# Gated cross-attention block: all inputs in one packed array, with constants and second bias loaded apart

**Profiler page.** How to read it: one execution, slowest core, us unless ns; L and a number is a source line. 1 busy time by engine, 2 the same in 40 slices (tenths; PEclk the granted TensorE clock), 3 DMA queues, 4 the chain that set the end, 5 groups by cost and what they waited for, 6 DMA issues and landing times.

```text
span 57.6 us, 1109 instructions
## 1 busy us (share of the span) xinstructions
PE 52.6 (91%) x351; PEld 45.5 (79%) x351; DVE 40.8 (71%) x96; ACT 33.6 (58%) x69; POOL 28.0 (49%) x59
## 2 busy tenths in 40 slices
PE   4999999978799978999999999999999999999910
PEld 1334776747678848998999999999999999999900
DVE  0074819398999399997789999996992996931130
ACT  4300460899689989696699999946548814000000
POOL 4037089578889895889970009999200000000000
DMA  0799999999930000000000000020002022023102
GB/s 0 188 272 341 413 366 378 388 412 465 381 131 0 0 0 23 0 0 0 0 6 0 0 0 11 0 91 0 0 0 91 0 91 91 0 91 97 65 32 91
DMA packets 3463, 6.50 MB, mean 113 GB/s; under 512 B 385, under 2 KB 1793, under 8 KB 3201
## 3 DMA queue, kind: packets, MB, share of 16 engines
q1 hardware_dynamic: 3456, 6.43, 30.8%
HBM read 5.38 MB, written 1.05 MB: 112 GB/s over the span
## 4 chain that ended last, share of the span: by engine, by line
PE 69%; POOL 11%; issue 10%; DVE 3%; ACT 2%; POOLq 0%; DVEq 0%
PE bank L610 27%; PE bank L595 25%; PE bank L616 8%; PE bank L545 3%; PE bank L557 3%; PE bank L572 3%; POOL rstd L209 2%; POOL q_sb L226 2%; POOL z_sb L232 2%; POOL rstd L220 1%; DVE stats L409 1%; ACT probs L297 1%; DVE z_sb L452 1%; DVE ctx_sum L398 1%; POOL var L215 1%
## 5 line engine op out<-in xcount | busy, mean ns | idle before, releaser
L595 PE MATMUL bank<-zT_hi,t 128*128 128x256 f32 x64 | 16.1, 291 | 0.0
L610 PE MATMUL bank<-t,act_hi 128*128 128x256 f32 x64 | 15.6, 284 | 0.0
L610 PE MATMUL bank<-t,act_lo 128*128 128x256 f32 x64 | 15.5, 283 | 0.0
L595 PE MATMUL bank<-zT_lo,t 128*128 128x256 f32 x64 | 15.5, 280 | 0.0
L322 ACT ACTIVATE bank<-bank,small_sb 128x256 f32<-128x256 f32 x32 | 12.8, 464 | 4.2 <-PE bank L595 3.8
L595 PEld LDWEIGHTS bank<-zT_hi,t 128*128 128x128 f32 x64 | 12.1, 188 | 0.2 <-DVE zT_lo L431 0.2
L610 PEld LDWEIGHTS bank<-t,act_lo 128*128 128x128 f32 x64 | 12.2, 191 | 0.0
L610 PEld LDWEIGHTS bank<-t,act_hi 128*128 128x128 f32 x64 | 12.2, 191 | 0.0
L595 PEld LDWEIGHTS bank<-zT_lo,t 128*128 128x128 f32 x64 | 12.1, 189 | 0.1
L446 DVE TENSOR_TENSOR act_lo<-bank,act_hi 128x512 fp32r<-128x512 f32 x16 | 10.5, 680 | 0.6 <-ACT act_hi L327 0.6
L297 ACT ACTIVATE probs<-bank 128x512 f32<-128x512 f32 x8 | 4.8, 598 | 7.5 <-PE bank L545 7.5
(11 more groups left out here) (39 smaller groups left out, 61.4 us busy)
## 6 DMA issues: line engine op xcount, KB each, us to landing
w_sb<-in_w SPq DMA_DIRECT2D x2, 1024.0 KB, 7.7
c_sb<-in_ctx SPq DMA_DIRECT2D x4, 256.0 KB, 5.2
ctxT<-in_ctx_t SPq DMA_DIRECT2D x4, 256.0 KB, 5.4
out_x<-z_sb SPq DMA_DIRECT2D x8, 128.0 KB, 1.7
x_sb<-in_x SPq DMA_DIRECT2D x3, 256.0 KB, 6.5
x_sb<-in_x SPq DMA_DIRECT2D x2, 128.0 KB, 2.2
small_sb<-in_small SPq DMA_DIRECT2D x1, 133.0 KB, 3.8
```

Source lines behind the costliest of these rows:

```text
L595: mm = nc.tensor.matmul(h_ps[u][:, i * PAIR_T:(i + 1) * PAIR_T], t1[:, j0 + i, c, :], part[:, c, k * PAIR_T:(k + 1) * PAIR_T], start=(c == ...
L610: mm = nc.tensor.matmul(o_ps[b % 2][:, 0:N], part[:, u, at:at + D], t2[:, j, :], start=(j == 0 and n == 0), stop=(j == FC - 1 and n == 1))
```

**Starting point.**

| | before |
|---|---|
| time, median of 3 runs | 59.6 us (59.2 to 59.92) |
| time of the profiled execution | 59.43 us |
| its span | 57.6 us |
| granted TensorE clock | 1.0 |
| busy: TensorE (matmul) | 52.6 us, 91% |
| busy: VectorE | 40.8 us, 71% |
| busy: ScalarE | 33.6 us, 58% |
| busy: GpSimd | 28.0 us, 49% |
| HBM read, written | 5.38 MB, 1.05 MB |

**Task.**

```python
def _bit_quant(w):
    scale = jnp.maximum(jnp.mean(jnp.abs(w)), 1e-8)
    return jnp.clip(jnp.round(w / scale), -1.0, 1.0)

def attention(Q, K, V):                       # each (8, 128, 256)
    x = jnp.einsum('bdn,bdm->bnm', Q, K) / sqrt(128)
    return jnp.einsum('bvn,bnm->bvm', V, jax.nn.sigmoid(x))

def ffn(x):                                   # 256 -> 1024 -> 256
    h = jnp.einsum('bsd,fd->bsf', x, _bit_quant(w1)) + b1
    return jnp.einsum('bsf,df->bsd', jax.nn.gelu(h), _bit_quant(w2)) + b2

x = x + tanh(g_xattn) * attention(layernorm(x), ctx, ctx)
out = x + tanh(g_ffn) * ffn(layernorm(x))
```

**Change tried.** The host puts all inputs into one flat array, in the order in which they are loaded, with a contiguous block for each transfer; each load reads its block as a matrix of 128 rows. The first two x transfers, of one batch each, read every second row of 1 KB before, and read a block of their own after. The array `small` (266 columns) becomes two blocks with two buffers, two semaphores and two transfers: `consts` (10 columns: first bias and gates) and `b2` (256 columns). So there are seventeen loads. The order of the other loads stays, and so does the order of the work on all engines. The waits of `z_transposes` and `mean` become arguments with the same values.

```diff
+CONSTS = FC + 2
+PAIR = 2 * N
+PARTS = (("x0", N), ("x1", N), ("ctx0", PAIR), ("x23", PAIR), ("ctx_t0", PAIR), ("ctx1", PAIR),
+         ("ctx_t1", PAIR), ("consts", CONSTS), ("b2", N), ("w1", WCOLS), ("x45", PAIR), ("ctx2", PAIR),
+         ("ctx_t2", PAIR), ("x67", PAIR), ("ctx3", PAIR), ("w2", WCOLS), ("ctx_t3", PAIR))
+def part(name):
+    at = 0
+    for other, width in PARTS:
+        if other == name:
+            return at, P * width
+        at += P * width
+    raise KeyError(name)
...
-        small_sb = sb("small_sb", [P, SMALL])
+        consts_sb = sb("consts_sb", [P, CONSTS])
+        b2_sb = sb("b2_sb", [P, N])
...
+            def load(name, to, done):
+                at, size = part(name)
+                sp.dma_start(to, packed[at:at + size].rearrange("(p w) -> p w", p=P)).then_inc(done, 16)
+
             def load_x(i, a, b):
-                k = a // 2
-                sp.dma_start(x_sb[:, a:b, :], x[k, :, a - 2 * k:b - 2 * k, :]).then_inc(x_in[i], 16)
+                load(("x0", "x1", "x23", "x45", "x67")[i], x_sb[:, a:b, :].rearrange("p b n -> p (b n)"), x_in[i])
...
             load_ct(1)
-            sp.dma_start(small_sb[:, :], small).then_inc(small_in, 16)
-            sp.dma_start(w1_sb[:, :, :, :], w1).then_inc(w_in[0], 16)
+            load("consts", consts_sb[:, :], consts_in)
+            load("b2", b2_sb[:, :], b2_in)
+            load("w1", w_flat[0], w_in[0])
             load_x(3, 4, 6)
...
             def bias(b):
-                pool.wait_ge(small_in, 16)
+                pool.wait_ge(b2_in, 16)
...
             def gate_tanh():
-                act_e.wait_ge(small_in, 16)
+                act_e.wait_ge(consts_in, 16)
```

More of the change, by code:

```diff
@@ L24 @@
 HALF = WCOLS // 2
-SMALL = FC + 2 + N
+CONSTS = FC + 2
[3 more added lines that the diff above has]
+         ("ctx_t2", PAIR), ("x67", PAIR), ("ctx3", PAIR), ("w2", WCOLS), ("ctx_t3", PAIR))
 SM_SCALE = float(D) ** -0.5
@@ L29 @@
 HALF_MEAN = 0.5 / (F * N)
+def part(name):
[5 more added lines that the diff above has]
+    raise KeyError(name)
 def flamingo_gated_block(
     nc: bass.Bass,
[L34 to L39, removed]
+    packed: bass.AP,
     out: bass.AP,
@@ L118, in flamingo_gated_block @@
         warm = nc.const_aps.tensor(1.0, [P, 512], BF16)
-        b1_of = [small_sb[:, j:j + 1] for j in range(FC)]
-        gates = small_sb[:, FC:FC + 2]
-        b2_row = small_sb[:, FC + 2:SMALL]
+        b1_of = [consts_sb[:, j:j + 1] for j in range(FC)]
+        gates = consts_sb[:, FC:CONSTS]
         x_of = [0, 1, 2, 2, 3, 3, 4, 4]
@@ L128, in flamingo_gated_block @@
         w_in = [sem("w1_in"), sem("w2_in")]
-        small_in = sem("small_in")
+        consts_in, b2_in = sem("consts_in"), sem("b2_in")
         ident_zero, ident_one, half_ready, column_ready = (
@@ L159, in _ @@
         def _(sp):
+            def load(name, to, done):
+                at, size = part(name)
+                sp.dma_start(to, packed[at:at + size].rearrange("(p w) -> p w", p=P)).then_inc(done, 16)
             def load_x(i, a, b):
-                k = a // 2
-                sp.dma_start(x_sb[:, a:b, :], x[k, :, a - 2 * k:b - 2 * k, :]).then_inc(x_in[i], 16)
+                load(("x0", "x1", "x23", "x45", "x67")[i], x_sb[:, a:b, :].rearrange("p b n -> p (b n)"), x_in[i])
             def load_c(k):
-                sp.dma_start(c_sb[:, 2 * k:2 * k + 2, :], ctx[k, :, :, :]).then_inc(c_in[k], 16)
+                load(f"ctx{k}", c_sb[:, 2 * k:2 * k + 2, :].rearrange("p b n -> p (b n)"), c_in[k])
             def load_ct(k):
-                sp.dma_start(ctxT[:, 2 * k:2 * k + 2, :, :], ctx_t[k, :, :, :, :]).then_inc(ct_in[k], 16)
+                load(f"ctx_t{k}", ctxT[:, 2 * k:2 * k + 2, :, :].rearrange("p b c d -> p (b c d)"), ct_in[k])
             load_x(0, 0, 1)
@@ L183, in _ @@
             load_c(3)
-            sp.dma_start(w2_sb[:, :, :], w2).then_inc(w_in[1], 16)
+            load("w2", w_flat[1], w_in[1])
             load_ct(3)
@@ L235, in bias @@
             def bias(b):
-                pool.wait_ge(small_in, 16)
+                pool.wait_ge(b2_in, 16)
                 pool.wait_ge(tg_done, 1)
                 pool.wait_ge(ctx_sum_done, b + 1)
-                nc.gpsimd.tensor_scalar(x1b[:, b, :], b2_row, tg[:, 1:2], ctx_sum[:, b:b + 1], ALU.mult,
+                nc.gpsimd.tensor_scalar(x1b[:, b, :], b2_sb[:, :], tg[:, 1:2], ctx_sum[:, b:b + 1], ALU.mult,
                                         ALU.add).then_inc(bias_done, 1)
@@ L559, in pv, with z_transposes @@
                 mm.then_inc(pv_done, 1)
-            def z_transposes(k):
+            def z_transposes(k, freed=None, count=0):
                 pe.wait_ge(ident_one, 1)
@@ L567, in z_transposes @@
                         pe.wait_ge(z_pool, other_rank(Z_ON_VECTOR, b))
-                if k >= 1:
-                    pe.wait_ge(zlo_done, k)
+                if freed is not None:
+                    pe.wait_ge(freed, count)
                 for b in range(2):
@@ L574, in z_transposes, with mean @@
                 mm.then_inc(z_tr, 1)
-            def mean(i):
+            def mean(i, freed=None, count=0):
                 pe.wait_ge(abs_done[i], 2)
-                if i == 1:
-                    pe.wait_ge(sum_done, 1)
+                if freed is not None:
+                    pe.wait_ge(freed, count)
                 mm = nc.tensor.matmul(mean_ps[:, 0:2], ones, row_abs[:, i, :], start=True, stop=True)
@@ L635, in _ @@
             scores(7)
-            z_transposes(1)
+            z_transposes(1, zlo_done, 1)
             pv(6)
@@ L640, in _ @@
             up(2, probs_done, 7)
-            mean(1)
+            mean(1, sum_done, 1)
             up(3)
-            z_transposes(2)
+            z_transposes(2, zlo_done, 2)
             up(4, sum_done, 2)
@@ L653, in _ @@
             up(11, lo_done, 7)
-            z_transposes(3)
+            z_transposes(3, zlo_done, 3)
             down(2, out_done, 1)
@@ L678 @@
     w2 = given["L0_ffn_w2"].T.reshape(FC, P, N).transpose(1, 0, 2)
-    small = np.empty((P, SMALL), np.float32)
-    small[:, 0:FC] = given["L0_ffn_b1"].reshape(FC, P).T
-    small[:, FC:FC + 1] = given["g_xattn"]
-    small[:, FC + 1:FC + 2] = given["g_ffn"]
-    small[:, FC + 2:SMALL] = given["L0_ffn_b2"]
-    laid_out = {"x": x, "ctx": ctx, "ctx_t": ctx_t, "w1": w1, "w2": w2, "small": small}
-    nc = bacc.Bacc("TRN2", target_bir_lowering=False, num_devices=1)
-    arrays, args = {}, []
-    for name, value in laid_out.items():
-        a = np.ascontiguousarray(value)
-        arrays[f"in_{name}"] = a
-        args.append(nc.dram_tensor(f"in_{name}", a.shape, mybir.dt.from_np(a.dtype), kind="ExternalInput").ap())
+    consts = np.empty((P, CONSTS), np.float32)
+    consts[:, 0:FC] = given["L0_ffn_b1"].reshape(FC, P).T
+    consts[:, FC:FC + 1] = given["g_xattn"]
+    consts[:, FC + 1:CONSTS] = given["g_ffn"]
+    b2 = np.broadcast_to(given["L0_ffn_b2"], (P, N))
+    blocks = {"x0": x[0, :, 0], "x1": x[0, :, 1], "consts": consts, "w1": w1, "w2": w2, "b2": b2}
+    for k in range(PAIRS):
+        blocks[f"ctx{k}"], blocks[f"ctx_t{k}"] = ctx[k], ctx_t[k]
+        if k:
+            blocks[f"x{2 * k}{2 * k + 1}"] = x[k]
+    packed = np.concatenate([np.ascontiguousarray(blocks[name]).reshape(-1) for name, _ in PARTS])
+    nc = bacc.Bacc("TRN2", target_bir_lowering=False, num_devices=1)
+    arrays = {"in_packed": packed}
+    args = [nc.dram_tensor("in_packed", packed.shape, mybir.dt.from_np(packed.dtype), kind="ExternalInput").ap()]
     args.append(nc.dram_tensor("out_x", (B, D, N), F32, kind="ExternalOutput").ap())
```

**Effect.** New time over old: 1.011, so slower.

| | before | after |
|---|---|---|
| time, median of 20 runs each | 59.99 us (59.2 to 60.44) | 60.72 us (59.9 to 63.15) |
| ratio | | 1.011, 95% interval 1.0071 to 1.0149: slower, by less than 2% |
| profiled execution, its span | 59.43, 57.6 us | 61.22, 59.4 us; in a second trace 60.08, 58.3 us |
| packets on the load and store queue | 3456 | 3600 |

The account below looks back on a forecast made before the run. Bound: DMA engines for loads; a chain from warm-up matmuls through attention pairs, mainly GpSimd, then TensorE from about 22 us. Sum: 59.6 + 0.2 - 0.05, about 59.8 us, range 59.1 to 60.5; faster 0.24, within 1% 0.48, slower 0.28.

Parts of the forecast that it names:

- The path: GpSimd step taking up statistics of batches 4 and 5: almost no slack, so 0.2 of 0.3 us lateness reaches the end.
- pace: Reads of the loads: packing leaves packet number and size alone; no slowdown term, only possible quickening, 59.0 us.
- the eight added 40-byte packets: Load queue, ahead of first weight and x of batches 4 and 5: 0 to 0.66 us per engine, estimated 0.3.
- A small gain: Gate's tanh on ScalarE: constants land earlier, but tanh follows the second score activation at once, so 0.05 us at most.
- The starting point: Time of the kernel before, from which the forecast sum began: 59.6 us.

**Why the prediction was wrong.**

**The main cause.** The whole stream of loads came more slowly: 351 GB/s between 5 and 11 us in the faster of two traces of the changed kernel and 321 in the other, against 386 before. So x of batches 4 and 5 was taken up 0.68 us later (1.82 in the other), GpSimd took up its statistics 0.68 us later (1.82), and the span grew by 0.7 us (1.8). The two traced executions took 60.08 and 61.22 us, and the median of 20, 60.72, lies between them. The measured ratio is 1.011 (1.0071 to 1.0149). The granted TensorE clock was 1.0 in both traces, as before, so it has no part in this. Why the loads slowed down was not found.

**The path was right.** The prediction said that GpSimd ends its z work and needs the statistics of batches 4 and 5 at the same time, so that a late x goes through to the end. Nine traces with this order of the loads agree; from the GpSimd step that takes up these statistics to the end it is always 44.8 to 45.0 us. In the table, "packed" is one array for all inputs, and "apart" means the constants and the second bias in two transfers:

| kernel of the trace | GB/s, 5 to 11 us | x of batch 4 taken up | GpSimd step | span |
|---|---|---|---|---|
| before | 386 | 11.43 | 12.76 | 57.6 |
| separate arrays, apart | 401 | 11.28 | 12.82 | 57.7 |
| packed, constants and bias in one transfer | 393 | 11.64 | 12.98 | 57.9 |
| packed, apart, later blocks realigned | 390 | 11.52 | 13.01 | 57.9 |
| separate, apart, four more small transfers | 348 | 11.83 | 13.16 | 58.1 |
| changed kernel, second trace | 351 | 12.11 | 13.44 | 58.3 |
| changed kernel, first trace | 321 | 13.25 | 14.58 | 59.4 |
| packed, apart, constants in 520-byte rows | 333 | 13.53 | 14.86 | 59.7 |
| packed, apart, four more small transfers | 307 | 13.78 | 15.11 | 60.1 |

In the five traces where x was taken up at 11.83 us or later, the GpSimd step stood exactly 1.33 us behind it: the statistics of two batches and a hand-over. In the four earlier ones it stood 1.33 to 1.54 us behind, since there GpSimd's own z was level with the statistics or later.

**The step that failed: pace.** The prediction reasoned that most transfers were contiguous blocks already, with packets of the same number and size after, and gave a slower pace of the reads no term. It counted only the eight added 40-byte packets of each DMA engine (nine came), as 0.3 us of lateness, of which 0.2 reach the end. The pace fell by 35 GB/s, which is 0.21 MB over 6 us, or 0.54 us at the old pace. This is not the time of the added packets: between 5 and 11 us the DMA engines were busy for a share of 0.98 in the faster trace and 0.91 in the other, against 1.03 before, and over the whole span of the slower trace all packets together took 281 us, against 284 before. The engines stood idle more, and why is open. The small transfer itself seems cheaper than the 0.3 us: with separate arrays, four more of them ahead of that x moved it by 0.55 us, 0.14 us each. Of the 0.73 us between the medians, 0.15 were forecast.

**A small gain became a loss.** The constants were to arrive earlier and give up to 0.05 us. In the faster trace they landed 4.2 us after their issue instead of 3.8 as part of the larger transfer, and the gate's tanh started at 8.18 us instead of 7.80, in the slower trace at 8.73. In five traces such a load of 5 KB took 3.7 to 4.7 us to land, and in three traces the one of 133 KB in its place 3.8 to 4.0, so the small one was not reliably sooner done. In the chain of waits of before, the tanh leads to GpSimd's z and so to the same GpSimd step. In the changed kernel x was later still (GpSimd waited 0.45 and 1.04 us more for the statistics), so the constants did not set the end there. Where x came early, in the changed kernel with an empty stretch that put its later blocks back to multiples of 128 KB, they did: the step came at 13.01 us instead of 12.76. As an estimate from the end of z in the changed kernel's traces (13.00 and 13.55 us, and 0.07 us more to the step, as in that kernel), the late tanh alone would have put the step at 13.07 and 13.62 us, 0.3 and 0.9 us later than before.

**Small transfers.** The Trainium skill (DMA: Bandwidth & Descriptors, section "Rules for kernel authors") advises to coalesce many small transfers, and says that under 64 KB one pays mostly overhead. The runs agree in direction: 0.14 us for 5 KB, which at 386 GB/s would take 0.013. The Trainium skill (same page, section "Specifications") puts the least size for the full rate at 512 bytes. That rule does not explain the slow pace alone, since a run with constants in rows of 520 bytes still showed 333 GB/s.

**What stays open.** Packing alone, with constants and bias in one transfer, measured 1.0037 (1.0001 to 1.0073); the split alone, with separate arrays, 1.0008 (0.9955 to 1.006); both 1.011. These intervals do not exclude a plain sum, and do not show one. By the medians of all runs packing alone cost 0.33 us, the split alone 0.42, and both 0.73 in one comparison and 1.31 in another, so it is not shown that the loss needs both. With x of batches 4 and 5 moved ahead of the first weight, packed and split took 1.0171 (1.0121 to 1.0222), on few runs and with an unclear verdict, and the kernel before in that order 1.002 (0.9988 to 1.0051). This suggests that the loss does not hang on that one landing alone. The late constants are the likeliest second way, by the estimate above, and a late first weight another, whose first use waited 1.7 to 2.1 us in the three traces with x at 13.25 us or later; the traces in that order are of the fastest runs and do not show which. Why the reads slow down, and why in some executions more than in others, was not found: moving the later blocks back to multiples of 128 KB left runs of 59.71 as well as 61.15 us.

**The starting point.** The sum began at 59.6 us, the median of three runs; over twenty it is 59.99. Of the 0.9 us between forecast and result, 0.4 are this.

**What to carry to other kernels.**

When a kernel's loads fill the queue for the first 16 us, look for the engine step that a load meets with no slack, and compare the GB/s and the busy share of the DMA engines in the stretch ahead of it in both traces before counting packets. Packing inputs that are contiguous per transfer already gave no fewer packets (3456 with packing alone, as before) and gained nothing here, and taking ten columns out of a transfer so that they come sooner made them come later in both traces of the changed kernel. Ask of every load that a change moves, however small, which chain it starts. Where executions spread, look at more than one trace of the changed kernel before explaining it.

**What the runs showed of the hardware.**

The pace of the same loads is not a constant of the kernel: two executions of the changed kernel read at 351 and 321 GB/s between 5 and 11 us, and one with only the first weight and one x exchanged at 403. In the one at 321 the DMA engines were not busier but less so (share 0.91, against 1.03 before), although SyncE had issued loads well ahead of them. A low pace can also come with full engines: with four more loads of 5 KB it was 348 GB/s at a share of 1.05. In the trace at 321 SyncE's own issues stretched at the same time, as its timeline shows:

```profile
4.94 0.43 SPq L171 DMA_DIRECT2D w_sb<-in_packed  x1
...
6.92 1.07 SPq L171 DMA_DIRECT2D x_sb<-in_packed  x1
8.04 0.74 SPq L171 DMA_DIRECT2D c_sb<-in_packed  x1
8.82 0.74 SPq L171 DMA_DIRECT2D w_sb<-in_packed  x1
```

The issue of the first weight took the usual 0.43 us, that of x of batches 6 and 7 took 1.07, against 0.44 before and 0.64 in the trace at 351 GB/s. Which of the two, the slower pace or the longer issues, brings the other is not shown.
